# Edge lists read as pairs, prepared in three lumps, with the rest of x on another DMA queue

**Trace summary.** The page is one execution under the profiler, slowest core; times in us unless marked ns, Lnnn a source line. Parts: engine busy times, 40 slices in busy tenths (PEclk is TensorE's granted clock), DMA queues, the critical chain, the costliest instruction groups (busy, mean ns, idle before and its releaser), DMA issues.

```text
span 1430.5 us, 33958 instructions
## 1 busy us (share of the span) xinstructions
PE 1261.1 (88%) x9659; PEld 1136.6 (79%) x9659; DVE 1111.7 (78%) x4133; ACT 654.7 (46%) x1503; POOL 374.5 (26%) x581
## 2 busy tenths in 40 slices
PE   0106999999997999999999999999999999994995
PEld 0105888888886688999999999999999999983773
DVE  3126999999998976888887788888788888764773
ACT  1103566655651244444444444444444444442772
POOL 4002333333332000211221121221121122113776
PEclk9758999999998999999999999999999999996998
DMA  3145111111118393000000000000000000042651
GB/s 94 12 75 115 43 37 41 39 39 43 38 44 236 89 252 95 9 7 8 7 15 7 7 7 8 7 10 12 7 7 7 8 7 15 7 126 83 197 175 40
DMA packets 66748, 74.29 MB, mean 52 GB/s; under 512 B 22680, under 2 KB 50182, under 8 KB 66517
## 3 DMA queue, kind: packets, MB, share of 16 engines
q1 hardware_dynamic: 49270, 46.78, 13.1%
q0 software_dynamic: 16624, 25.78, 6.1%
q10 hardware_dynamic: 816, 1.31, 0.3%
HBM read 37.43 MB, written 40.44 MB: 54 GB/s over the span
## 4 chain that ended last, share of the span: by engine, by line
PE 68%; DVE 10%; issue 6%; DMA 4%; POOL 1%; DVEq 1%; ACT 0%; POOLq 0%; ACTq 0%; SPq 0%
PE ps L925 20%; PE ps L926 19%; PE ps L915 9%; PE ps L835 6%; PE ps L818 6%; DMA tokens_in<-nobody 3%; PE ps L1055 2%; DVE ohr L1180 2%; PE ps L1064 2%; DVE vals L1158 2%; PE ps L1045 1%; DVE x_sb L1327 1%; DVE den L1260 1%; PE ps L860 1%; DVE x_sb L1284 1%
## 5 line engine op out<-in xcount | busy, mean ns | idle before, releaser
L925 PE MATMUL ps<-yy,cnt_T 128*126 128x258 f32 x2450 | 662.1, 303 | 7.2 <-DVE x_sb L1327 5.7
L926 PE MATMUL ps<-yy,cnt_T 128*126 128x256 f32 x2450 | 610.4, 281 | 0.0
L745 ACT CAST cnt_T<-ps 128x512 fp32r<-128x512 f32 x625 | 358.9, 578 | 407.4 <-PE ps L915 404.6
L925 PEld LDWEIGHTS ps<-yy,cnt_T 128*126 128x126 f32 x2450 | 460.1, 188 | 16.1 <-DVE x_sb L1327 9.5
L926 PEld LDWEIGHTS ps<-yy,cnt_T 128*126 128x126 f32 x2450 | 459.7, 188 | 0.0
L1298 DVE TENSOR_SCALAR ohs<-iota_b,cols 128x256 bf16<-128x256 bf16 x1225 | 354.2, 289 | 0.0
L1297 DVE TENSOR_SCALAR oht<-iota_b,cols 128x128 bf16<-128x128 bf16 x1225 | 309.6, 253 | 10.5 <-PE ps L915 4.7
L915 PE MATMUL ps<-ohs,oht 128*128 128x256 bf16 x1225 | 237.6, 277 | 1.2 <-DVE ohs L1298 1.2
L835 PE MATMUL ps<-wkv_h,xt_h 128*125 128x512 f32 x100 | 36.9, 451 | 86.2 <-DVE xt_l L1203 57.8
L597 POOL TENSOR_SCALAR fve<-x_sb 125x1 f32<-125x1 f32 x50 | 13.7, 274 | 325.5 <-DVE x_sb L1347 285.7
L915 PEld LDWEIGHTS ps<-ohs,oht 128*128 128x128 bf16 x1225 | 76.4, 98 | 28.1 <-DVE ohs L1298 1.4
(11 more groups left out here) (198 smaller groups left out, 2051.6 us busy)
## 6 DMA issues: line engine op xcount, KB each, us to landing
y_table<-yt SPq DMA_DIRECT2D x50, 250.0 KB
yy<-y_table POOLq DMA_DIRECT2D x6, 1792.0 KB, 12.7
tokens_in<-nobody SPq DMA_DIRECT2D x2, 5200.0 KB, 30.9
xs<-tokens_in SPq DMA_DIRECT2D x40, 260.0 KB, 3.2
x_sb<-in_x SPq DMA_DIRECT2D x1, 4928.0 KB
w_sb<-in_w SPq DMA_DIRECT2D x1, 2088.1 KB
w_sb<-in_w SPq DMA_DIRECT2D x1, 2048.0 KB
yy<-y_table POOLq DMA_DIRECT2D x1, 1536.0 KB, 7.8
```

What stands on the lines that cost most here:

```text
L745: act.copy(cnt_T[par][:].rearrange("p t h n -> p (t h n)"), ps[:, BANK[par], 0:(256 if par == 2 else 512)]).then_inc(a_cn, 1)
L925: pe.matmul(ps[0:NB + 1, 2 + h, 0:D + 2], w, yy[:, g, D:YW], start=(first and t == 0), stop=False)
L926: mm = pe.matmul(ps[0:NB + 1, 2 + h, 0:D], w, yy[:, g, 0:D], start=False, stop=(last and g == NG - 1))
```

**Starting point.**

| | before |
|---|---|
| measured time, median of 3 | 1432.75 us |
| the profiled execution: time / span | 1432.3 / 1430.5 us |
| PE busy | 1261.1 us (88%) |
| DVE (VectorE) busy | 1111.7 us (78%) |
| ACT (ScalarE) / POOL (GpSimd) busy | 654.7 (46%) / 374.5 us (26%) |
| PE in 40 slices of 35.8 us | 0106999999997999999999999999999999994995 |
| DVE in the same slices | 3126999999998976888887788888788888764773 |

**Reference program.**

```python
xn = layernorm(x)
x = x + gnn(xn, src, dst) + linear_attention(xn)   # 8 heads, elu+1 feature maps
x = x + moe(layernorm(x))                          # 32 experts, the best one per token
# gnn: agg[d] = sum over edges (s, d) of xn[s];  xn @ W1.T + b1 + (agg / cnt) @ W2.T + b2
```

**Change tried.** The host hands src and dst over interleaved as well (`pairs`), so that a group's edges come in one transfer; the group loads are counted on three semaphores, and prepared in lumps of 4, 8 and 37 groups behind steps 4, 7 and 14. The first group's load doesn't wait for the counted beginnings. The rest of x is issued by GpSimd ahead of its constants. Routing lags one step more (LATE 5), the loops peel 16 steps where they peeled 8, the constants for the counting come first, and the count's reduction is halved by an addition.

```diff
-BEGIN = 10
-LATE = 4
+CUTS = (0, 4, 12, NG)
+LATE = 5
+PEEL = 16
...
+        ends = prep.enter_context(nc.sbuf_tensor("ends", [128, 2 * EC], I32))[:].rearrange("p (e k) -> p e k", k=2)
+        src_i, dst_i = (ends[:, :, k:k + 1].rearrange("p e a -> p (e a)") for k in range(2))
...
+            def load_window(w, begin):
+
+                sp.dma_start(ends[:, w * GC:(w + 1) * GC], pairs[bass.ds(begin, GE), :].rearrange("(p c) k -> p c k", c=GC)
+                             ).then_inc(r_win[sum(w >= c for c in CUTS[1:])], 16)
+
             sp.dma_start(dst_rows[:], dst[0:128 * ER].rearrange("(p c) -> p c", c=ER)).then_inc(r_ld, 16)
             for a, b in HALVES:
                 sp.dma_start(x_sb[a:b, 0:EARLY, 0:D], x_v[a:b, 0:EARLY]).then_inc(s_in0, 16)
+            load_window(0, 0)
+            sp.wait_ge(r_start, 1)
+            for w in range(1, NG):
+                load_window(w, sp.value_load(starts[0:1, w:w + 1], min_val=0, max_val=E - GE))
             sp.dma_start(bias_sb[:], bias3.rearrange("a d -> () a d").to_broadcast([128, 3, D])).then_inc(s_w, 16)
             sp.dma_start(wp_sb[:], wproj.rearrange("(c p) o -> p c o", p=128)).then_inc(s_w, 16)
-            sp.wait_ge(r_start, 1)
-            for w in range(NG):
-                begin = sp.value_load(starts[0:1, w:w + 1], min_val=0, max_val=E - GE)
-                for t, a in ((src_i, src), (dst_i, dst)):
-                    sp.dma_start(t[:, w * GC:(w + 1) * GC], a[bass.ds(begin, GE)].rearrange("(p c) -> p c", c=GC)).then_inc(r_win[int(w >= BEGIN)], 16)
-            for a, b in HALVES:
-                sp.dma_start(x_sb[a:b, EARLY:NS, 0:D], x_v[a:b, EARLY:NS]).then_inc(s_in, 16)
...
             gp.memset(mhalf[:], -0.5).then_inc(q_c, 1)
+            gp.memset(nobody[:], 0.0).then_inc(q_c, 1)
+            for a, b in HALVES:
+                gp.dma_start(x_sb[a:b, EARLY:NS, 0:D], x_v[a:b, EARLY:NS]).then_inc(s_in, 16)
             gp.wait_ge(q_c, 6)
...
-                if isinstance(s, int) and s == 3:
+                if isinstance(s, int) and s == 11:
                     act.wait_ge(r_prep, 2)
...
-            then(v.tensor_reduce(row_n[:], below[:].rearrange("p (w k) -> p w k", w=NG), mybir.AxisListType.X, ALU.add))
+            then(v.tensor_tensor(below[:, :, 0:NR2 // 2], below[:, :, 0:NR2 // 2], below[:, :, NR2 // 2:NR2], ALU.add))
+            then(v.tensor_reduce(row_n[:], below[:, :, 0:NR2 // 2], mybir.AxisListType.X, ALU.add))
...
-                v.wait_ge(r_win[int(w0 > 0)], 32 * (w1 - w0))
+                v.wait_ge(r_win[part], 16 * (w1 - w0))
...
-                      AHEAD + 7, {2: first_part, 4: second_part, LATE + NG + 1: checks})
+                      PEEL, {LATE - 1: first_part, LATE + 2: second_part, LATE + 9: third_part})
+            checks()
             fit()
```

More of the change, by code:

```diff
@@ L135, in of_step, with gps_layer @@
     return range(min(2, NG - 2 * q))
-def gps_layer(nc, x, src, dst, wkv, wyz, wq, wproj, bias3, rw, rb, w1, w2, out):
+def gps_layer(nc, x, src, dst, pairs, wkv, wyz, wq, wproj, bias3, rw, rb, w1, w2, out):
     y_table = nc.dram_tensor("y_table", [N, 2 * D], F32).ap()
@@ L232, in gps_layer @@
         row_i = prep.enter_context(nc.sbuf_tensor("row_i", [128, NR], I32))
-        below = prep.enter_context(nc.sbuf_tensor("below", [128, NG * NR2], BF16))
-        src_i, dst_i, nb_i, blk_i = (prep_buffer(n, I32) for n in ("src_i", "dst_i", "nb_i", "blk_i"))
+        below = prep.enter_context(nc.sbuf_tensor("below", [128, NG * NR2], BF16))[:].rearrange("p (w k) -> p w k", w=NG)
+        prep.enter_context(nc.sbuf_tensor("first_queries", [128, 512], F32))
+        ends = prep.enter_context(nc.sbuf_tensor("ends", [128, 2 * EC], I32))[:].rearrange("p (e k) -> p e k", k=2)
+        src_i, dst_i = (ends[:, :, k:k + 1].rearrange("p e a -> p (e a)") for k in range(2))
+        nb_i, blk_i = (prep_buffer(n, I32) for n in ("nb_i", "blk_i"))
         tile_f, half_f = (prep_buffer(n) for n in ("tile_f", "half_f"))
@@ L357, in gps_layer @@
         r_rows, r_start = sem("r_rows"), sem("r_start")
-        r_win = [sem(f"r_win{k}") for k in range(2)]
+        r_win = [sem(f"r_win{k}") for k in range(3)]
         r_oh, r_pre, pe_rk, r_prod, r_r, r_ohr, v_val, pe_rt, a_rv, r_ready = (sem(n) for n in (
@@ L441, in _ @@
         def _(gp):
-            gp.memset(nobody[:], 0.0).then_inc(r_pad, 1)
             gp.memset(row_w[:], 1000.0).then_inc(r_pad, 1)
+            gp.iota(iota_w[:], [[1, NG], [0, 2]], base=0, channel_multiplier=0, allow_small_or_imprecise_dtypes=True).then_inc(r_pad, 1)
+            gp.memset(ones_f[:], 1.0).then_inc(r_pad, 1)
             gp.memset(ident[:], 0.0).then_inc(q_c, 1)
@@ L446, in _ @@
             gp.memset(before[:], 1.0).then_inc(q_c, 1)
-            gp.memset(ones_f[:], 1.0).then_inc(q_c, 1)
             gp.memset(restart[:], 1.0).then_inc(q_c, 1)
             gp.memset(mhalf[:], -0.5).then_inc(q_c, 1)
+            gp.memset(nobody[:], 0.0).then_inc(q_c, 1)
+            for a, b in HALVES:
+                gp.dma_start(x_sb[a:b, EARLY:NS, 0:D], x_v[a:b, EARLY:NS]).then_inc(s_in, 16)
             gp.wait_ge(q_c, 6)
@@ L457, in _ @@
             for t, pattern, base, mult in ((iota_b, [[1, 256]], 1, 0), (iota_r, [[1, 128], [0, 2]], 0, 0),
-                                           (iota_i, [[1, NI], [0, GC]], -NI, 0), (iota_w, [[1, NG], [0, 2]], 0, 0),
-                                           (base_f, [[128, NG]], -1, 0)):
+                                           (iota_i, [[1, NI], [0, GC]], -NI, 0), (base_f, [[128, NG]], -1, 0)):
                 gp.iota(t[:], pattern, base=base, channel_multiplier=mult, allow_small_or_imprecise_dtypes=True).then_inc(q_c, 1)
-            gp.wait_ge(r_pad, 2)
-            gp.memset(nobody[:, C_ID:C_ID + 1].bitcast(I32), NOBODY).then_inc(r_pad, 1)
+            gp.memset(nobody[:, C_ID:C_ID + 1].bitcast(I32), NOBODY).then_inc(q_c, 1)
             gp.iota(x_sb[:, :, C_ID:C_ID + 1].bitcast(I32), [[1, NS], [0, 1]], base=0, channel_multiplier=NS).then_inc(q_c, 1)
@@ L505, in _ @@
             low_weights()
-            run_mixed(gp, [(AHEAD, NS, of_pair(root1)), (AHEAD + 4, NS, add_root), (AHEAD + 4, NS, add_exponents)], AHEAD + 7)
+            run_mixed(gp, [(AHEAD, NS, of_pair(root1)), (AHEAD + 4, NS, add_root), (AHEAD + 4, NS, add_exponents)], PEEL)
             gp.wait_ge(s_w, 32)
@@ L728, in _ @@
             run_mixed(act, [(AHEAD + 1, NS, of_pair(norm)), (LATE + 2, NG, store_slots), (AHEAD + 3, NS, kv_act), (AHEAD + 2, NS, xt_high),
-                            (AHEAD, NS, of_pair(less_mean))], AHEAD + 7)
+                            (AHEAD, NS, of_pair(less_mean))], PEEL)
             def keep_turned(g, par):
@@ L798, in fit @@
                 pe.matmul(ps[0:1, 1, 0:2], ones_f[:, 0:1], good[:, 0:2], start=True, stop=True).then_inc(pe_fit, 1)
-            pe.wait_ge(q_c, 15)
+            pe.wait_ge(r_pad, 3)
             pe.wait_ge(r_rows, 1)
             pe.matmul(ps[0:1, 4, 0:NG], ones_f[:, 0:1], row_n[:], start=True, stop=True).then_inc(pe_rows, 1)
+            pe.wait_ge(q_c, 15)
             def ranks(g, par):
@@ L865, in _ @@
             run_mixed(pe, [(LATE + 2, NG, route), (AHEAD + 5, NS, context), (AHEAD + 3, NS, kvyz), (AHEAD + 2, NS, tr), (LATE, NG, ranks)],
-                      AHEAD + 7, {LATE + NG + 2: fit})
+                      PEEL)
+            fit()
             pe.wait_ge(r_fit, 1)
@@ L1080, in _ @@
             v.wait_ge(r_ld, 16)
-            v.wait_ge(r_pad, 2)
-            v.wait_ge(q_c, 15)
+            v.wait_ge(r_pad, 3)
             then(v.tensor_scalar(row_i[:], dst_rows[:].rearrange("p (k r) -> p k r", r=ROW)[:, :, 0:1].rearrange("p k a -> p (k a)"),
@@ L1086, in _ @@
             over_w = [128, NG, NR2 // 2, 2]
-            then(v.tensor_tensor(below[:].rearrange("p (w k b) -> p w k b", w=NG, b=2),
+            then(v.tensor_tensor(below.rearrange("p w (k b) -> p w k b", b=2),
                                  row_w[:].rearrange("p (a k b) -> p a k b", a=1, b=2).to_broadcast(over_w),
                                  iota_w[:].rearrange("p (w a b) -> p w a b", a=1, b=2).to_broadcast(over_w), ALU.is_lt))
-            then(v.tensor_reduce(row_n[:], below[:].rearrange("p (w k) -> p w k", w=NG), mybir.AxisListType.X, ALU.add))
+            then(v.tensor_tensor(below[:, :, 0:NR2 // 2], below[:, :, 0:NR2 // 2], below[:, :, NR2 // 2:NR2], ALU.add))
+            then(v.tensor_reduce(row_n[:], below[:, :, 0:NR2 // 2], mybir.AxisListType.X, ALU.add))
             v.sem_inc(r_rows, 1)
@@ L1096, in _, with prepare @@
             v.sem_inc(r_prep, 1)
-            def prepare(w0, w1):
+            def prepare(part):
+                w0, w1 = CUTS[part], CUTS[part + 1]
                 a, b = w0 * GC, w1 * GC
-                v.wait_ge(r_win[int(w0 > 0)], 32 * (w1 - w0))
+                v.wait_ge(r_win[part], 16 * (w1 - w0))
                 then(v.tensor_scalar(nb_i[:, a:b], src_i[:, a:b], (NS + 1) / 2, 1.0 / NS, ALU.add, ALU.mult))
```

(9 more changed lines are left out.)

**Estimate beforehand.** The prediction took SyncE's issue of the group loads to bound the first 130 us; a gain of 57 us less about 9.5 and 5 left 43 to 44, so 1389, stated as 1388 us, range 1375 to 1401.

**After the run.** The edit saved 2.4% of the run time.

The changed kernel takes 1398.93 us, the median of four runs (1396.84 to 1400.03), beside 1433.14 us of the kernel before on the same chip. The ratio is 0.9757, with a 95% interval from 0.974 to 0.9774: faster by 34 us. The forecast was 1388 us with a range of 1375 to 1401.

The account below looks back on a forecast made before the run.

Parts of the forecast that it names:

- The stores behind the loads: First stage, SyncE's order: table stores follow every group load, so the pipeline stands in steps 6 and 7 until about 78 us.
- the 78: Time the pipeline goes on: group loads end near 70 us, plus 2 for four issues, some 6 for data and store.
- The 6 us for the small loads' data and the store: Before ScalarE's copy for tile 2: some 6 us for the four small loads' data and the store of tile 0.
- the sum: First stage: gain of 57 us before step 8, less 9.5 for lumps and about 5 for routing, leaving 43 to 44.
- the first term: Start of the first stage: step 8 reached at 78 us instead of 135.45, a gain of 57 us.
- What is given back: Work moved behind step 8's start: lumps of 8 and 37 groups, about 9.5 us, and one routing group, about 5.
- one more routing group at 5: VectorE after step 8's start: one routing group more than before, about 5 of a step's 6.3 us.
- 43 to 44: Net gain in us claimed for the whole kernel, all from the first stage, giving 1389 us.
- After the stage: Stages behind the first: they simply start when it ends, with no gain or loss of their own.
- A slower steady step: Rival: lag or longer peel makes each of 50 steps 1 us longer, about 1439 us; given little, slower 0.02.

**Why the prediction was right.**

The main cause of the gain is that the first store of the table is issued at 72.25 us and not at 116.49. ScalarE may overwrite that store's buffer, and with it the whole pipeline of the first stage goes on, at 78.54 us and not at 128.79, 50.25 us earlier. Five parts make up that difference in the two traces: the group loads begin 4.4 us earlier (14.25 and not 18.68), they take 56.0 us and not 76.2, the 17.0 us in which SyncE issued the rest of x are gone, the small loads ahead of the store take 2.0 us and not 4.6, and the store is done 6.3 us after its issue and not 12.3. An earlier store could not have done this alone: in the kernel before, VectorE had the rest of x only at 126.76 us, 2 us ahead of the store, and in the changed kernel x comes from the other queue and VectorE has no wait for it left.

The runs confirm it from both sides. With the stores moved between the group loads, and all else as changed, the kernel gained another 2.2% (ratio to the kernel before 0.9539 after 0.9757), or 31 of the 32.4 us for which VectorE had stood. With two transfers per group again the gain fell from 34 us to 6.6 (1435.2 us, beside 1441.75 of the kernel before on that chip), and with the rest of x on SyncE again to 8.5 (1433.29 beside 1441.75). With both undone the kernel was 12 us slower than before.

**The stores behind the loads.** The prediction said that the pipeline would stand until about 78 us because the stores follow all group loads in SyncE's order. The trace has 78.54, and the mechanism is the one it named; that the number came out so closely is in part luck. Two sizes that made up the 78 were off and cancelled: a group load costs 1.10 us of issue where nothing holds it up, as forecast, but the 48 took 56 us and not 54, because some issues were held up, for up to 2.3 us, while x was on its way (with x issued behind them the 48 took 52.9); and they began at 14.25 us, earlier than the 16 assumed. The 6 us for the small loads' data and the store, for which the prediction showed no row, measured 6.3. Of the kernel before it named VectorE's waits for the groups and for x and left out that the store's wait ended last there too, at 128.79 us; the sum was not touched by that, as it took VectorE's 135.45 us as measured.

**Where the pipeline stands.** The sum took 78 us as the time at which step 8 begins. That was the step that failed: VectorE stood inside step 7, with two of its eleven operations done, and had 5.4 us of that step still to do when it went on at 79.81. It came to the end of step 7 at 85.19, so that the first term was 50.3 us and not 57.

**What is given back.** The lumps of 8 and 37 groups, which in the kernel before were done in the shadow of later waits, took 3.05 and 7.59 us after the wait, 10.6 where 9.5 was said. The rest of the stage took 3.9 us longer than before, where the prediction put one more routing group at 5; the trace has one more of each of the six routing operations of VectorE there, and 0.9 us less waiting. So the stage ended 50.3 - 10.6 - 3.9 = 35.7 us earlier, by the traces 433.29 - 397.59 = 35.7. The forecast had 43 to 44, and the measured time lies 11 us above the 1388 forecast, only 2 us inside the end of the range.

**After the stage.** The prediction let the later stages follow unchanged. The profiled executions differ by 32.7 us, 3.0 less than at the stage's end. The stretch of 860 us behind it is alike in both, and the 3.0 us appear in the last one, the experts, which took 140.2 us at a granted clock of 0.84 where it had 137.2 at 0.87. This is one execution of each; the medians differ by 34.2. That stretch goes with the chip and the granted clock more than with the kernel: in four of the other runs, on another chip, it took 146.7 to 147.1 us at a clock of 0.81 to 0.83, whether the first stage had ended at 367 or at 426 us. Whether the change has a part in the 3.0 us was not tried.

**The rivals.** A slower steady step did not come about: VectorE is busy for all of 200 to 300 us in both traces, with 174 and 173 operations. That smaller lumps let VectorE go on, the other natural reading of the change, falls with two runs: with groups 4 to 48 in one lump behind step 7 the kernel was not slower (ratio 0.9722), and with the lumps kept but both changes to SyncE's queue undone the kernel was 0.8% slower than before. The reverse, SyncE's queue as changed with the old lumps, lag and peel, was not run, nor the lag and the peel one by one. An estimate from the rows: VectorE would have had the last group at about 72 us, prepared 39 groups in 7.1 us and ended step 7 three steps of 6.3 us later, at about 98, with the store done at 78.54 and no wait for it; the changed kernel ends step 7 at 85.19 and then pays 10.6 + 3.9 us, which is as if it had ended it at 99.7. By this estimate the lumps and the lag bring about nothing beside the changed queue either.

**The queue behind the times.** With the rest of x ahead of it in SyncE's queue the store was done 14.5 us after its issue, 3 us after VectorE had x; without x there, 6.3 us. The Trainium skill says in "DMA: Bandwidth & Descriptors", section "Queues, rings and completion order", that SyncE and ScalarE each own one row of rings on the same 16 DMA engines, that an engine consumes a ring in order, and that it takes turns between rows. The traces agree: the store took 8.3 us more behind x in the same row, while loads in SyncE's row overtook the x that GpSimd had issued before them: VectorE had the first four groups, three of them issued from 14.25 us on, at 29.56 us, while the two parts of x, issued from 2.95 us on, took 31.8 and 36.3 us to land.

**What to carry to other kernels.**

Before making loads cheaper, read the whole program of the engine that issues them: what stands behind them in its order, and who waits for that. A wait that shows 11.73 us may be the one that bounds the start, if other waits keep its engine from reaching it until late; take those away and it shows its whole length, 33.38 us here. And work that lay in the shadow of a wait, like the preparation here, becomes a cost once it is moved behind the wait that remains.

**What the runs showed of the hardware beside this.**

Issuing a transfer can itself take long. SyncE was held for 16.4 to 17.0 us by the issue of 5.5 MB of x in rows of 1 KB, while GpSimd was done with the issue of the same two transfers in 2.91 us, though x took alike long to land: 31.8 and 36.3 us for its two parts from GpSimd, and 34 us from SyncE (68.95 to 103.22). While x from GpSimd was on its way, single issues on SyncE took up to 4.79 us (9 KB) and 2.26 us (18 KB) where 0.33 is usual. With x issued behind the group loads none of these took longer than 0.49 us. That halving the number of transfers saved 29 us, and not the 22 that 48 times 0.45 us would make, comes from there: some 10 us were held up with two transfers per group and 3 with one. What held them, the traces don't show.

GpSimd's first selection took 1.99 us in the changed kernel and 0.28 in the kernel before. These are the rows of GpSimd in the changed kernel, from the issue of x on:

```profile
2.95 2.91 POOL L458 DMA_DIRECT2D x_sb<-in_x  x2
5.85 1.99 POOL L461 TENSOR_SCALAR_AFFINE_SELECT ident<-ident 128x128 f32<-128x128 f32 x1
7.81 1.29 POOL L461 TENSOR_SCALAR_AFFINE_SELECT ident_b<-ident_b 128x128 bf16<-128x128 bf16 x1
9.07 0.28 POOL L463 TENSOR_SCALAR_AFFINE_SELECT before<-before 128x128 bf16<-128x128 bf16 x1
```

And these of VectorE, which before the change had started only after these three selections:

```profile
5.39 2.30 DVE L1095 TENSOR_TENSOR below<-row_w,iota_w 128x4116 bf16<-128x4116 bf16 x1
7.73 1.23 DVE L1098 TENSOR_TENSOR below<-below 128x2058 bf16<-128x2058 bf16 x1
9.00 2.30 DVE L1099 TENSOR_REDUCE row_n<-below 128x49 f32<-128x2058 bf16 x1
```

The two slow selections end within 0.2 us of the two operations of VectorE that read two tensors, and the third, beside a reduction of one tensor, takes its 0.28 us. The issue of x on GpSimd is not the reason: with x issued by SyncE again, two other selections beside the same two operations took 1.42 and 1.18 us, which in the changed kernel, beside neither, take 0.32 and 0.31. The Trainium skill says in "SBUF — State Buffer", section "Who interferes with whom", that a VectorE instruction with two SBUF inputs contends with a GpSimd instruction that reads SBUF; the traces agree. It cost nothing here, as all of this lies ahead of the wait for the store.
